# Finishing seven blocks of a masked attention by plain transposes, with the scaling moved into the adds and the last feature to ScalarE

### What is the reference?

```python
y = norm(x, axis=-1)                          # x: 4096 x 128, adj: 4096 x 4096 of 0 and 1
A = exp(tanh((x @ x.T / (y @ y.T)) * b / 8) * 8) * adj
A = A / sum(A, axis=-1)
out = layernorm(x + (A @ x) @ W.T + bias)     # over the 128 features, eps 1e-5
```

### What was edited?

The seven blocks that are finished whole are turned by plain fp32 transposes against the identity into one bank. The unscaling goes into the adds into `acc`: `fsum` holds the factor for the 127 feature rows and 1 for the row of the sums. The transposed block has 127 features and the sum of weights; ScalarE makes the last feature with a copy scaled by -1 whose sum goes to the last column, ahead of the squares. The eighth block still uses `restore`.

```diff
-        return TZ[:, :, 0:2 * (D + 2)].rearrange("p a (c n) -> p a c n", c=2)
+        return TZ[:, 0, :].rearrange("p (c n) -> p c n", n=P)
...
-            def sums_unscaled():
-                pool.wait_ge(s_g, 5)
-                for n, part in enumerate((frow, grow)):
-                    nc.gpsimd.affine_select(out=part[:, :], in_=part[:, :], compare_op=ALU.not_equal, ...
+            def scale_of_sums():
+                pool.wait_ge(s_g, 4)
+                nc.gpsimd.affine_select(out=fsum[:, :], in_=fsum[:, :], compare_op=ALU.is_ge, fill=1.0, base=-F, ...
...
             def variance(n):
                 for c in range(C):
                     m = C * ORDER[n] + c
                     act.wait_ge(s_y, C * n + c + 1)
+                    nc.scalar.activation(junk[:, c, 0:F], y[:, m, 0:F], ACT.Copy, scale=-1.0,
+                                         accum_out=y[:, m, F:D]).then_inc(s_rest, 1)
+                for c in range(C):
+                    m = C * ORDER[n] + c
+                    act.wait_ge(s_rest, C * n + c + 1)
                     done = nc.scalar.activation(junk[:, c, :], y[:, m, :], ACT.Square, accum_out=var[:, m:m + 1])
                 done.then_inc(s_ssy, 1)
...
             def add_X(t):
-                nc.vector.tensor_tensor(part, accX[:, :], part, ALU.add).then_inc(s_acc, 1)
+                if t.q == 0:
+                    dve.wait_ge(s_fsum, 1)
+                nc.vector.scalar_tensor_tensor(part, accX[:, :], fsum[:, 0:1], part, ALU.mult, ALU.add).then_inc(s_acc, 1)
...
             def add_D(t):
-                    nc.vector.tensor_scalar(part, accD[:, :], frow[:, 0:1], None, ALU.mult).then_inc(s_acc, 1)
+                    nc.vector.tensor_scalar(part, accD[:, :], f[:, 0:1], None, ALU.mult).then_inc(s_acc, 1)
                 else:
-                    nc.vector.tensor_copy(part, accD[:, :]).then_inc(s_acc, 1)
+                    nc.vector.tensor_scalar(part, accD[:, :], fsum[:, 0:1], None, ALU.mult).then_inc(s_acc, 1)
...
             def residual(n):
-                    nc.vector.scalar_tensor_tensor(y[:, m, :], final_of(n)[:, c // 2, c % 2, 0:D], rs[:, m:m + 1],
-                                                   xrow[:, m, :], ALU.mult, ALU.add).then_inc(s_y, 1)
+                    nc.vector.scalar_tensor_tensor(y[:, m, 0:F], final_of(n)[:, c, 0:F], rs[:, m:m + 1],
+                                                   xrow[:, m, 0:F], ALU.mult, ALU.add).then_inc(s_y, 1)
...
             def finish(n):
-                if n == 0:
-                    pe.wait_ge(s_restore, 1)
                 for c in range(C):
-                    done = nc.tensor.matmul(final_of(n)[:, c // 2, c % 2, 0:D + 1], acc[:, C * K + c, :],
-                                            restore[:, :], start=True, stop=True)
+                    done = nc.tensor.transpose(final_of(n)[:, c, :], acc[:, C * K + c, :], ident[:, :])
                 done.then_inc(s_fT, 1)
```

More of the change, by code:

```diff
@@ L63, in adj_attention_layernorm @@
         f = sb("f", [P, 1])
-        frow = sb("frow", [P, 1])
+        fsum = sb("fsum", [P, 1])
         grow = sb("grow", [P, 1])
@@ L112, in adj_attention_layernorm @@
         s_g = sem("s_g")
-        s_rows = sem("s_rows")
+        s_fsum = sem("s_fsum")
         s_restore = sem("s_restore")
@@ L157, in adj_attention_layernorm @@
         s_y = sem("s_y")
+        s_rest = sem("s_rest")
         s_ssy = sem("s_ssy")
@@ L388, in scaled @@
                     .then_inc(s_xsP, 1)
-            def sums_unscaled():
-                pool.wait_ge(s_g, 5)
-                for n, part in enumerate((frow, grow)):
-                    nc.gpsimd.affine_select(out=part[:, :], in_=part[:, :], compare_op=ALU.not_equal, fill=1.0, base=-F,
-                                            pattern=[[0, 1]], channel_multiplier=1).then_inc(s_rows, 1)
+            def scale_of_sums():
+                pool.wait_ge(s_g, 4)
+                nc.gpsimd.affine_select(out=fsum[:, :], in_=fsum[:, :], compare_op=ALU.is_ge, fill=1.0, base=-F,
+                                        pattern=[[0, 1]], channel_multiplier=1).then_inc(s_fsum, 1)
             def low_queued(t, h):
@@ L428, in _ @@
                 if g == 1:
-                    sums_unscaled()
+                    scale_of_sums()
                 if units[g].split:
@@ L738, in common_scale @@
                 nc.vector.reciprocal(f[:, :], grow[:, :]).then_inc(s_g, 1)
-                nc.vector.reciprocal(frow[:, :], grow[:, :]).then_inc(s_g, 1)
-                dve.wait_ge(s_g, 4)
-                nc.vector.tensor_scalar(grow[:, :], grow[:, :], 1.0, None, ALU.mult).then_inc(s_g, 1)
+                nc.vector.reciprocal(fsum[:, :], grow[:, :]).then_inc(s_g, 1)
             def restored():
-                dve.wait_ge(s_rows, 2)
+                dve.wait_ge(s_g, 2)
                 dve.wait_ge(s_id, 7)
@@ L783, in add_D @@
                     if t.a == 0:
-                        dve.wait_ge(s_rows, 1)
-                    nc.vector.tensor_scalar(part, accD[:, :], frow[:, 0:1], None, ALU.mult).then_inc(s_acc, 1)
+                        dve.wait_ge(s_g, 3)
+                    nc.vector.tensor_scalar(part, accD[:, :], f[:, 0:1], None, ALU.mult).then_inc(s_acc, 1)
                 else:
-                    nc.vector.tensor_copy(part, accD[:, :]).then_inc(s_acc, 1)
+                    nc.vector.tensor_scalar(part, accD[:, :], fsum[:, 0:1], None, ALU.mult).then_inc(s_acc, 1)
             def residual(n):
                 K = ORDER[n]
-                sums = final_of(n)[:, :, :, D]
+                sums = final_of(n)[:, :, F]
                 if n == 0:
@@ L794, in residual @@
                 dve.wait_ge(s_fT, n + 1)
-                nc.vector.reciprocal(rs[:, block_of(K)].rearrange("p (a c) -> p a c", a=2), sums).then_inc(s_rs, 1)
+                nc.vector.reciprocal(rs[:, block_of(K)], sums).then_inc(s_rs, 1)
                 dve.wait_ge(s_rs, n + 1)
@@ L1048, in last_chunk @@
                     pe.wait_ge(s_vN, 1)
+                    pe.wait_ge(s_restore, 1)
                 nc.tensor.matmul(S[:, i, 0:D + 1], acc[:, C * LASTBLOCK + i, :], restore[:, :], start=True, stop=False)
```

### Where does the old version spend its time?

How to read it: one execution, slowest core, us unless ns; L and a number is a source line. 1 busy time by engine, 2 the same in 40 slices (tenths; PEclk the granted TensorE clock), 3 DMA queues, 4 the chain that set the end, 5 groups by cost and what they waited for, 6 DMA issues and landing times.

```text
span 338.5 us, 4823 instructions
## 1 busy us (share of the span) xinstructions
PE 319.3 (94%) x1652; PEld 170.5 (50%) x1652; DVE 248.9 (74%) x372; ACT 254.0 (75%) x420; POOL 279.7 (83%) x201
## 2 busy tenths in 40 slices
PE   6689999999999999999999999989999999999985
PEld 5445544545454445554555554444545465464554
DVE  3998876579567776479777478686878777787786
ACT  5857868668875978678968759776869579688575
POOL 2921269979999999999999999999998969789772
PEclk9999999999999999999999999999999999999999
DMA  7999864986497399977499988779999997833033
GB/s 212 415 384 420 350 254 79 330 367 249 83 340 322 62 261 349 296 308 302 132 275 331 233 373 284 205 271 251 402 218 362 254 375 202 287 56 67 2 114 135
DMA packets 63480, 86.43 MB, mean 255 GB/s; under 512 B 51552, under 2 KB 52320, under 8 KB 55264
## 3 DMA queue, kind: packets, MB, share of 16 engines
q1 hardware_dynamic: 63312, 86.06, 77.6%
q10 hardware_dynamic: 144, 0.07, 0.1%
HBM read 71.43 MB, written 2.10 MB: 217 GB/s over the span
## 4 chain that ended last, share of the span: by engine, by line
PE 61%; ACT 12%; DVE 11%; POOL 10%; issue 5%; POOLq 0%; DVEq 0%
PE S L923 16%; PE accX L1000 6%; PE accX L1011 6%; PE accX L1001 6%; PE accD L982 6%; PE accD L974 5%; PE accD L976 5%; PE TZ L947 5%; POOL DL L420 4%; DVE M L764 4%; ACT S L511 4%; POOL XSL L401 3%; ACT S L513 2%; PE accD L960 2%; ACT XH L520 2%
## 5 line engine op out<-in xcount | busy, mean ns | idle before, releaser
L420 POOL TENSOR_TENSOR DL<-M,DH 128x1024 f16<-128x1024 f32 x64 | 136.5, 2132 | 5.8 <-ACT DH L535 2.6
L511 ACT ACTIVATE S<-S,scale 128x1024 f32<-128x1024 f32 x72 | 78.4, 1089 | 54.1 <-PE S L923 54.1
L755 DVE SCALAR_TENSOR_TENSOR M<-S,M 128x1024 f32<-128x1024 f32 x56 | 68.3, 1220 | 51.7 <-ACT S L513 51.6
L764 DVE SCALAR_TENSOR_TENSOR M<-S,M 128x1024 f32<-128x1024 f32 x72 | 87.4, 1215 | 15.6 <-ACT S L513 15.5
L513 ACT ACTIVATE S<-S 128x1024 f32<-128x1024 f32 x72 | 72.6, 1008 | 2.3
L413 POOL CAST DH<-M 128x1024 f16<-128x1024 f32 x52 | 54.0, 1038 | 23.0 <-DVE M L764 20.6
L923 PE MATMUL S<-xhi 128*128 128x512 f16 x144 | 54.7, 380 | 6.3 <-DVE M L764 4.6
L401 POOL TENSOR_TENSOR XSL<-M,XSH 128x1024 f16<-128x1024 f32 x24 | 51.3, 2137 | 5.1 <-ACT XSH L528 5.1
L923 PE MATMUL S<-xlo,xhi 128*128 128x512 f16 x144 | 54.6, 379 | 0.0
L923 PE MATMUL S<-xhi,xlo 128*128 128x512 f16 x144 | 54.6, 379 | 0.0
L974 PE MATMUL accD<-DH,vH 128*128 128x512 f16 x128 | 48.5, 379 | 1.4 <-POOL DH L413 1.4
(11 more groups left out here) (128 smaller groups left out, 352.4 us busy)
## 6 DMA issues: line engine op xcount, KB each, us to landing
M<-in_adj SPq DMA_DIRECT2D x64, 1024.0 KB, 7.7
xrow<-in_x SPq DMA_DIRECT2D x8, 256.0 KB, 5.0
xT<-in_xt SPq DMA_DIRECT2D x8, 256.0 KB, 7.0
out<-xrow SPq DMA_DIRECT2D x7, 256.0 KB, 2.0
XH<-XSH SPq DMA_TRANSPOSE x12, 4.3
XL<-XSL SPq DMA_TRANSPOSE x12, 4.4
out<-xrow SPq DMA_DIRECT2D x3, 64.0 KB, 1.5
wrow<-in_wt SPq DMA_DIRECT2D x1, 64.0 KB, 3.6
```

The source lines that it names most:

```text
L420: nc.gpsimd.tensor_tensor(DL[t.d % 2][:, part, :], M[slot(t.tileD)][:, part, :], DH[t.d % 2][:, part, :], ALU.subtract).then_inc(s_LD, 1)
L511: nc.scalar.activation(half, half, ACT.Tanh, scale=scale[:, :]).then_inc(s_tanh, 1)
L755: nc.vector.scalar_tensor_tensor(tile, S[:, part, :], PSCALE, tile, ALU.mult, ALU.mult) \
L764: nc.vector.scalar_tensor_tensor(tile, S[:, part, :], PSCALE, tile, ALU.mult, ALU.mult) \
```

### What were the times without the change?

| | |
|---|---|
| time, median of 3 runs | 340.41 us (340.28 to 340.78) |
| time of the profiled execution | 340.23 us |
| its span in the trace | 338.5 us |
| busy TensorE, VectorE, ScalarE, GpSimd | 319.3, 248.9, 254.0, 279.7 us |
| share of TensorE, ScalarE, VectorE, GpSimd in the chain that ended last | 61%, 12%, 11%, 10% |

### What was predicted before the run?

The prediction took a chain of waits alternating between TensorE and ScalarE to bound the last stretch: 3 x 1.16 - 3 x 0.44 + 1.0 (tail) = 3.2 us more, giving 343.5 us, range 342.2 to 344.8.

### Faster or slower?

The kernel now needs 0.58% more time.

The changed kernel takes 342.54 us (342.44 to 342.72) where the kernel before takes 340.37 us on the same chip: 2.17 us more, a ratio of 1.0058 with a 95% interval of 1.0046 to 1.007. The profiled execution took 342.72 us, its span is 341.0 us against 338.5.

What follows compares the result with a forecast made beforehand.

Steps and rivals of the forecast that it cites:

- ScalarE's copies count whole behind blocks one, three and five: Last stretch, ScalarE's squares running into exponentials: 1.16 us more arrives whole behind each of these blocks, 3 x 1.16 us.
- Behind blocks two and four they hide: Last stretch, behind these two finished blocks: ScalarE has an idle gap, so its added copies cost nothing.
- A copy with a sum costs as much as a square with a sum: ScalarE, per finished block: four squares with sums took 1.16 us; four copies with sums should cost the same again.
- TensorE's saving counts three times 0.44 us in the parts between: TensorE, per block: four plain transposes (0.45 us) replace eight passes (0.89 us); the saving counts only between ScalarE's parts.
- VectorE's adds keep their length: VectorE's adds into `acc`: they keep their shape and should keep their length; the setup saves little.
- The tail adds 1.0 us: Tail: seventh block's squares lie on the chain; an earlier transpose gives back at most 0.18 us, so about 1.0 us more.

### Why the prediction held, and where its sum was off

The main cause of the 2.17 us: ScalarE's negating copies, 1.16 us for each finished block. Those of the first, third and fifth block stand on the chain that sets the end and arrive whole, those of the sixth and seventh in part. With all copies left out the changed kernel took 338.65 us, 1.78 us less than the kernel before; the copies alone, added to the kernel before, cost 3.90 us (344.15 against 340.25). The rest of the change, above all what the plain transposes save on TensorE, gives back 1.7 to 1.8 us of that.

The direction, the mechanism and the place held; one step, the length of VectorE's adds, was wrong, and one term, the tail behind the last unit, was mis-sized. The forecast was 343.5 us (342.2 to 344.8), slower; 342.54 us came out.

- **ScalarE's copies count whole behind blocks one, three and five.** Right. The three stretches in which the chain runs through ScalarE grew by 1.15, 1.15 and 1.16 us, and with these three blocks' copies left out the kernel took 339.94 us, 0.49 us less than the kernel before. The sign beforehand was ScalarE running without a gap into exponentials for which VectorE (0.62 us) and then TensorE (0.27 us) already waited.
- **Behind blocks two and four they hide.** Right: leaving them out there left the time at 342.56 us. They fill the 1.03 us for which ScalarE had waited for TensorE's scores at both places.
- **A copy with a sum costs as much as a square with a sum.** Right: four took 1.15 to 1.17 us, 0.29 us each. The Trainium skill, "VectorE: DVE Perf Modes", in the section on the TRN2 errata, has ScalarE's operations on SBUF cost 224 cycles and one more for each element, at 1.2 GHz; for 127 elements that is, as an estimate, 0.29 us. The trace agrees.
- **TensorE's saving counts three times 0.44 us in the parts between.** Right: the two TensorE parts between ScalarE's three stretches shrank by 0.46 and 0.45 us. The part ahead of them began 0.19 us later (the first block's transposes at 272.38 us, where the products began at 272.19) and yet ended 0.27 us earlier.
- **VectorE's adds keep their length.** Wrong, with next to no effect. An add with a scale took 0.742 us instead of 0.680, a scaled copy 0.743 instead of 0.680; 28 adds and six copies make 2.1 us of busy time, almost the measured loss. But with the adds alone changed the kernel took 340.44 us against 340.43: the likeness of the two numbers is chance.
- **The tail adds 1.0 us.** This term was mis-sized: it measured 0.22 us, from the deviation of the first five blocks (2.28 us later than before) to that of the seventh (2.50 us later). It had been made of the seventh block's copies alone, 1.16 us less what ScalarE's wait of 0.18 us could give back. Three parts make it up. First, a gain that was not foreseen: the first small VectorE operation behind the deviation of the first blocks took 1.24 us before, while GpSimd was subtracting, and ended with the subtraction; the copies delayed its start to 0.04 us before the subtraction's end, and it took 0.18 us (1.06 less). Secondly, a loss that was not foreseen: the sixth block's copies and squares now end later than TensorE's first chunk of the eighth block, so VectorE waits 1.10 us for the sixth block's deviation, where it had waited 0.79 us for TensorE. From the deviation of the first blocks (2.28 us later) to VectorE's first operation on that chunk (331.87 us instead of 330.22, 1.65 later) this makes 0.63 us less, which is the gain of 1.06 less some 0.4. Thirdly, the seventh block's copies, priced at 1.0 us with the earlier transposes counted in, added 0.85 us (from 1.65 to 2.50): ScalarE came to that block 0.30 us earlier behind the chunk (331.87 to 333.07, where it had been 330.22 to 331.72), more than the 0.18 us allowed for. With both blocks' copies left out the kernel came to 341.01 us, 1.4 us less of the loss.

The sum was thus about 1 us too high (3.2 against 2.17 between the medians, or 2.5 between the two spans), because the small operation became short (1.06 less), which the sixth block's copies (0.4 more) took back in part; the 0.3 us between medians and spans is scatter of single executions. That the small operation is long when it falls into the subtraction was forecast for the kernel without copies behind blocks one, three and five: there it met the subtraction again and took 1.23 us, and 339.94 us came out where 340.1 had been forecast.

### What carries over to other kernels?

Moving work from a busy engine to a less busy one pays only by the stretch: TensorE at 94% and ScalarE at 75% of the span said that the move was good, but in the last stretch the two take turns on the chain, and each microsecond put into ScalarE's turn is paid in full while one put into its gap is free. Look for who already waits for the engine that gets the work, at each place where the work will stand. Here the same copies cost 1.16 us where exponentials that VectorE and TensorE waited for came next, and nothing where ScalarE would have waited for scores next.

### What did the runs show of the hardware?

A VectorE operation of 20 elements for each partition, SBUF to SBUF, takes 0.18 us or 1.24 us, and the long ones are those that began in the middle of a GpSimd subtraction in SBUF. In the kernel before the operation began at 321.26 us within GpSimd's operation of 320.33 to 322.46 us and ended at 322.50; in the run without copies behind blocks one, three and five it began at 320.07 us within one of 319.15 to 321.28 and ended at 321.30. In the changed kernel GpSimd was done at 323.58 us and the operation, from 323.54, took 0.18. A larger one, the scaling of 128 elements by a factor for each partition, took 0.56 us instead of 0.29 where it began in a GpSimd multiplication (before: 334.18 us, in one of 333.62 to 334.66). The Trainium skill, "SBUF — State Buffer", section "Who interferes with whom", says that a VectorE instruction in a two-port mode, which `tensor_scalar`, the kind of both operations, can enter, contends with GpSimd for a pair of ports, and that whoever starts first holds the pair for its whole instruction. These traces agree, as the small operation ends within 0.04 us of GpSimd's and the larger within 0.08; the mode itself is not seen in a trace. No run here moved GpSimd's operation by itself.

With a multiplication put into it, an add from PSUM into SBUF over 512 elements took 0.742 us where the plain add took 0.680; a scaled copy likewise took 0.743 where the plain copy took 0.680 (means over 28 adds and six copies). No run here shows the reason.
